# The third layer's residual, split: half of the columns by the vector engine, half by TensorE

## The edit

In the third layer the product of tap 5 is made in two halves of 384 columns. The first half goes into the `spread` buffer, and the vector engine adds the first half of `kept` to it into slot 6; the second half goes straight into slot 6. The second half of `kept` is added to `acc` by TensorE with the identity, after its add of the second half of slot 8, at the fifth tap of the next tile. The fetch into `kept` now also waits for that matmul.

```diff
--- before.py
+++ after.py
@@ -208,6 +208,8 @@
         sum_step = sem("sum_step")
         acc_ready = sem("acc_ready")
         residual_joined = sem("residual_joined")
+        residual_added = sem("residual_added")
+        half_ready = sem("half_ready")
         pair_ready = sem("pair_ready")
         leaky_done = sem("leaky_done")
         tile_done = sem("tile_done")
@@ -315,7 +317,7 @@
 
         @block.sync
         def _(sp):
-            for primed in (normed_ready, product_ready, tile_done, leaky_done, low_ready, conv_stored, residual_joined, columns_done, x_in,
+            for primed in (normed_ready, product_ready, tile_done, leaky_done, low_ready, conv_stored, residual_joined, residual_added, columns_done, x_in,
                            pair_ready, *stored, *paired):
                 sp.sem_inc(primed, PRIMED)
             sp.sem_inc(sum_step, SUM_PRIMED)
@@ -427,12 +429,14 @@
                 def fetch(i):
 
                     sp.wait_ge(residual_joined, im * TILES + i - 1 + PRIMED)
+                    sp.wait_ge(residual_added, im * TILES + i - 1 + PRIMED)
                     sp.dma_start(kept[:, i % 2, :], y_dram[:, i * TILE:(i + 1) * TILE]).then_inc(kept_in[i % 2], 16)
 
                 sp.wait_ge(product_ready, (im * PER_IMAGE + 2 * TILES) * TAPS + PRIMED)
                 sp.wait_ge(y_out, (im + 1) * (TILES * 16))
                 for i in range(2):
                     sp.wait_ge(residual_joined, im * TILES + PRIMED)
+                    sp.wait_ge(residual_added, im * TILES + PRIMED)
                     sp.dma_start(kept[:, i, :], y_dram[:, i * TILE:(i + 1) * TILE]).then_inc(kept_in[i], 16)
                 piece = 0
                 for i in range(TILES):
@@ -859,7 +863,7 @@
                         for pos, tap in enumerate(order(ddf, i)):
                             buf = (par + pos) % 2
                             slot = (SLOTS_0 if own else SLOTS).get(tap)
-                            if (own and tap in PAIRED) or (ddf == 2 and tap == JOINED):
+                            if own and tap in PAIRED:
                                 dst = psum_rows(spread[buf])
                                 slot = None
                             elif not own and tap == 0:
@@ -894,6 +898,14 @@
                             if split and tap not in PAIRED:
                                 nc.vector.tensor_tensor(out=dst, in0=patch, in1=psum_rows(spread[buf]),
                                                         op=ALU.mult).then_inc(product_ready, 1)
+                            elif ddf == 2 and tap == JOINED:
+                                scale = cf[:, 1, tap:tap + 1]
+                                nc.vector.scalar_tensor_tensor(
+                                    out=psum_rows(spread[buf], 0, 2), in0=patch[:, 0:2, :], scalar=scale,
+                                    in1=psum_rows(spread[buf], 0, 2), op0=ALU.mult, op1=ALU.mult).then_inc(half_ready, 1)
+                                nc.vector.scalar_tensor_tensor(
+                                    out=flat(prod[:, slot, CHUNK:TILE]), in0=patch[:, 2:4, :], scalar=scale,
+                                    in1=psum_rows(spread[buf], 2, 2), op0=ALU.mult, op1=ALU.mult).then_inc(product_ready, 1)
                             else:
                                 nc.vector.scalar_tensor_tensor(
                                     out=dst, in0=patch, scalar=cf[:, min(ddf, 1), tap:tap + 1],
@@ -914,12 +926,11 @@
                                 mean(im, 1)
                                 channel_weigh(im, 1)
                             if ddf == 2 and tap == JOINED:
-                                dve.wait_ge(product_ready, n * TAPS + pos + 1 + PRIMED)
+                                dve.wait_ge(half_ready, im * TILES + i + 1)
                                 dve.wait_ge(kept_in[par], (im * (TILES // 2) + i // 2 + 1) * 16)
-                                if (count := freed(im, ddf, i, SLOTS[JOINED])) is not None:
-                                    dve.wait_ge(sum_step, count)
-                                nc.vector.tensor_tensor(out=flat(prod[:, SLOTS[JOINED], :]), in0=flat(kept[:, par, :]),
-                                                        in1=psum_rows(spread[buf]), op=ALU.add).then_inc(residual_joined, 1)
+                                nc.vector.tensor_tensor(out=flat(prod[:, slot, 0:CHUNK]), in0=flat(kept[:, par, 0:CHUNK]),
+                                                        in1=psum_rows(spread[buf], 0, 2),
+                                                        op=ALU.add).then_inc(residual_joined, 1)
                             if pos == 2 and (second := ahead(ddf, i, 2, more)):
                                 normalise(n + 2, second[0])
                             if ddf == 2 and more:
@@ -1039,6 +1050,10 @@
                     add(SLOTS[7], 0)
                 if tap == 4:
                     add(SLOTS[7], 1)
+                    if ddf == 2:
+                        pe.wait_ge(kept_in[par], (im * (TILES // 2) + i // 2 + 1) * 16)
+                        nc.tensor.matmul(psum_rows(acc, 2, 2), lhsT=ident[:], rhs=flat(kept[:, par, CHUNK:TILE]),
+                                         start=False, stop=False, skip_group_check=True).then_inc(residual_added, 1)
                 if tap == 5:
                     pe.wait_ge(sum_step, added(im, ddf, i + 1))
                     add(par, 0, stop=True)
```

## The program it belongs to

```python
def _ddf_mul(x, cf, sf):                       # each DDF layer
    for t in range(9):
        u, v = t // 3, t % 3
        patch = xp[:, :, u:u + H, v:v + W]     # padded x
        out = out + patch * cf[:, :, t, None, None] * sf[:, t:t + 1, :, :]

# block 0: DDF, leaky ReLU, 3x3 convolution, + x
out = ddf0(x); out = where(out >= 0, out, 0.1 * out)
y = x + conv3x3(out) + bc
# block 1: DDF, ReLU, DDF, + y      (the last two DDFs are layers 2 and 3)
out = relu(ddf1(y))
return y + ddf2(out)                           # "+ y" is the residual that the change touches
```

## Where the time went without the edit

| | before |
|---|---|
| time, median of 3 (lowest to highest) | 13352.09 us (13347.51 to 13352.87) |
| the profiled execution: its time, its span | 13336.68 us, 13334.9 us |
| vector engine (DVE) busy | 12215.0 us (92%) |
| GpSimd (POOL) busy | 11450.7 us (86%) |
| TensorE (PE) busy | 11405.7 us (86%) |
| scalar engine (ACT) busy | 4583.9 us (34%) |
| L898 DVE, products into `prod` from `img_b`, x2688 | 2592.1 us, 1008 ns each |
| L921 DVE, the residual add, x384 | 366.7 us, 955 ns each, 91.9 us idle before them |
| L1001 PE, adds to `acc`, x8640 | 4065.1 us, 555 ns each |
| mean granted TensorE clock | 0.927 |

### Profiler output for the unedited kernel

How to read it: one execution, slowest core, us unless ns; L and a number is a source line. 1 busy time by engine, 2 the same in 40 slices (tenths; PEclk the granted TensorE clock), 3 DMA queues, 4 the chain that set the end, 5 groups by cost and what they waited for, 6 DMA issues and landing times.

```text
span 13334.9 us, 240359 instructions
## 1 busy us (share of the span) xinstructions
PE 11405.7 (86%) x62523; PEld 4017.7 (30%) x62523; DVE 12215.0 (92%) x14926; ACT 4583.9 (34%) x12561; POOL 11450.7 (86%) x6200
## 2 busy tenths in 40 slices
PE   6888988888888898888988888888888888888888
PEld 2332323223232232322323223232232323323233
DVE  7999998999989999999999999999999999999999
ACT  2332423324233242332423334233342333423333
POOL 6888988889888898888988889888898888888888
PEclk9999989999899998999989999899998999989999
DMA  3241422424224242232422314223242232422322
GB/s 69 61 113 50 114 56 64 108 51 115 55 67 106 51 115 52 69 104 53 117 51 69 103 52 117 51 73 100 53 117 49 78 94 55 117 48 79 95 55 88
DMA packets 1189002, 1044.46 MB, mean 78 GB/s; under 512 B 345026, under 2 KB 1088834, under 8 KB 1187522
## 3 DMA queue, kind: packets, MB, share of 16 engines
q1 hardware_dynamic: 1187522, 1027.43, 28.9%
HBM read 401.05 MB, written 471.86 MB: 65 GB/s over the span
## 4 chain that ended last, share of the span: by engine, by line
issue 38%; PE 34%; DVE 12%; POOL 11%; ACT 2%; POOLq 1%; DVEq 1%; SPq 0%; ACTq 0%; DMA 0%
PE acc L1001 17%; POOL prod L488 11%; PE spread L1027 8%; PE acc L1072 7%; DVE prod L898 5%; DVE acc L898 3%; ACT result L562 2%; DVE spread L898 1%; DVE img_a L835 1%; PE p_chain L975 1%; POOLq L481 1%; DVEq L885 0%; PE p_norm L985 0%; DVE prod L810 0%; PE p_norm L990 0%
## 5 line engine op out<-in xcount | busy, mean ns | idle before, releaser
L488 POOL TENSOR_TENSOR prod<-prod 128x768 f32<-128x768 f32 x6192 | 11449.9, 1852 | 1872.3 <-DVE prod L810 863.1
L898 DVE SCALAR_TENSOR_TENSOR prod<-img_a,cf,spread 128x768 f32<-128x768 f32 x5600 | 5457.7, 1009 | 560.9 <-PE spread L1027 502.5
L1027 PE MATMUL spread<-filters,wcopy 54*128 54x384 bf16 x20736 | 3564.0, 347 | 1387.1 <-DVE prod L898 852.0
L1001 PE MATMUL acc<-prod,ident 128*128 128x384 f32 x8640 | 4065.1, 555 | 73.2 <-POOL prod L488 44.5
L1072 PE MATMUL acc<-img_b,wconv 128*64 128x384 f32 (+1 forms) x19200 | 3048.8, 522 | 325.9 <-DVE img_a L835 321.8
L1027 PEld LDWEIGHTS spread<-filters,wcopy 54*128 54x128 bf16 x20736 | 976.3, 93 | 6206.7 <-DVE prod L898 3131.7
L898 DVE SCALAR_TENSOR_TENSOR prod<-img_b,cf,spread 128x768 f32<-128x768 f32 x2688 | 2592.1, 1008 | 60.2 <-PE spread L1027 53.9
L1001 PEld LDWEIGHTS acc<-prod,ident 128*128 128x128 f32 x8640 | 1329.7, 193 | 880.4 <-issue 734.8
L528 ACT ACTIVATE parts<-p_norm 128x192 bf16<-128x192 f32 x1152 | 381.2, 331 | 2749.6 <-PE p_norm L985 2749.3
L1072 PEld LDWEIGHTS acc<-img_b,wconv 128*64 128x64 f32 (+1 forms) x19200 | 919.9, 141 | 1284.3 <-issue 1223.3
L523 ACT ACTIVATE parts<-p_norm 128x192 bf16<-128x192 f32 x1152 | 381.5, 331 | 2648.7 <-DVE p_norm L726 2645.8
(11 more groups left out here) (93 smaller groups left out, 5713.3 us busy)
## 6 DMA issues: line engine op xcount, KB each, us to landing
parts_dram<-parts SPq DMA_DIRECT2D x1152, 144.0 KB, 1.9
img_b<-result SPq DMA_DIRECT2D x1536, 96.0 KB, 2.2
y_dram<-img_a SPq DMA_DIRECT2D x384, 384.0 KB, 2.6
kept<-y_dram SPq DMA_DIRECT2D x384, 384.0 KB, 3.3
result_dram<-result SPq DMA_DIRECT2D x768, 192.0 KB, 3.2
img_a<-in_x SPq DMA_DIRECT2D x330, 384.0 KB, 5.5
filters<-parts_dram SPq DMA_DIRECT2D x2304, 40.5 KB
img_a<-in_x SPq DMA_DIRECT2D x30, 432.0 KB, 6.1
```

The lines of the kernel that those rows point to most:

```text
L488: nc.gpsimd.tensor_tensor(out=total, in0=total, in1=prod[:, (SLOTS_0 if own else SLOTS)[tap], :], op=ALU.add).then_inc(sum_step, 1)
L898: nc.vector.scalar_tensor_tensor(out=dst, in0=patch, scalar=cf[:, min(ddf, 1), tap:tap + 1], in1=psum_rows(spread[buf]), op0=ALU.mult, op1 ...
L1001: return nc.tensor.matmul(psum_rows(acc, 2 * chunk, 2), lhsT=ident[:], rhs=flat(prod[:, slot, chunk * CHUNK:(chunk + 1) * CHUNK]), start=F ...
L1027: mm = nc.tensor.matmul(psum_rows(spread[(par + pos) % 2], 2 * chunk, 2), lhsT=wcopy[c, tap, :], rhs=flat(filters[c, par, :]), start=True, ...
```

## Expected

The vector engine was taken as busiest in the third layer, with TensorE's gapless chain binding ahead of the sixth product. A 0.6 to 0.8 us delay against 0.5 saved, centre 0.21 on about 370 tiles, added 78 us: 13430 us, range 13350 to 13500.

## Measured

About level: a run takes 0.23% more time than it did.

| | before | after |
|---|---|---|
| time, median (lowest to highest), 14 runs each | 13352.61 us (13345.08 to 13368.61) | 13384.06 us (13363.15 to 13398.54) |
| ratio, 95% interval | | 1.0023 (1.0016 to 1.0030) |
| the profiled execution's span | 13334.9 us | 13383.7 us |
| DVE busy | 12215.0 us | 12107.7 us |
| PE busy | 11405.7 us | 11649.4 us |

The kernel became 31 us slower. The vector engine has 107 us less work and TensorE 244 us more.

A forecast was written before the change was run, and what follows sets the result against it.

The forecast's parts named there:

- the right sign: Whole kernel: predicted slower with chance 0.72, within 0.2% with 0.15, faster with 0.13.
- TensorE's chain has no room ahead of the sixth spread: Third-layer tile: spreads and adds run without a gap; the sixth spread ends 0.04 us before the sixth product starts.
- The matmul's price: Ahead of the sixth spread: the new fp32 matmul starts the sixth product 0.6 to 0.8 us late.
- The halves' gain: Vector engine, third-layer tile: three half-width operations take about 1.65 us instead of 2.15, saving 0.5 us per tile.
- The net: Third-layer tile: plus 0.1 to 0.3 us, centre 0.21, on about 370 tiles, 78 us more.
- the later fetch: Fetch of the kept tile: though later, it is still several us ahead of its use.
- the queue's wait: Experiments' rival one: the fetch, held for the matmul, delays the sync engine's queue and costs the gain; no chance given.
- GpSimd set the tile: Experiments' rival two: GpSimd's five adds, 5 x 1.9 us, set the third-layer tile, stopping it at 9.48 us; no chance given.

The follow-up runs named there:

- the matmul alone: Kernel before plus one more fp32 TensorE matmul at the fifth tap of each third-layer tile, vector work and fetch unchanged: 13618.29 us against 13338.67, ratio 1.0208.
- the halves alone: Changed kernel without TensorE's new matmul and the fetch's wait for it, leaving out the second half's residual: 13156.74 us, ratio 0.9865 of the kernel before.

## Review

### Why the prediction of a slower kernel had the sign right and the size wrong

The main cause of the outcome: in a steady third-layer tile the cost and the saving cancel. A "spread" is TensorE's copy of a tap's spatial filter into PSUM, and the sixth product of a tile, the one that is now made in halves, needs the sixth spread. TensorE's new matmul stands ahead of it and delays the sixth product by 0.64 us (from 4.97 to 5.62 us in the tile). The three half-width operations give back 0.63 us (1.52 us to the seventh product instead of 2.15). The tile takes 9.91 us instead of 9.90. Each was shown alone: with the matmul alone the tile took 10.54 us and the kernel 13618 us against 13339; with the halves alone 9.27 us and 13157 us.

So the 31 us that the kernel lost are not the loss that was forecast, and the right sign was luck. The steady net of 0.016 us a tile makes 5 us over the 304 tiles from the second to the twentieth of each image. The rest lies where the forecast had nothing, as the last two points below say.

- **That TensorE's chain has no room ahead of the sixth spread: right.** The prediction read 0.04 us of slack between the end of the sixth spread and the sixth product. The trace after shows 0.59 us of idle time there, 222 us in all; with the matmul alone it is 0.59 us too. With the matmul moved behind the sixth spread, and the fetch of the kept tile moved to the end of the sync engine's step, the idle time was gone and the kernel took 0.9973 of the time before.
- **The matmul's price, 0.6 to 0.8 us: at its lower end.** It measured 0.64 us, and the sum used about 0.7. The 0.84 us row (from an add to the next spread) holds the change from one kind of matmul to the other; a like matmul right behind costs less. The Trainium skill's page "FP8 and Floating Point Precision", section "TensorE Precision Notes", has true fp32 take four passes through the array. By that, as an estimate, 384 columns x 4 at 2.4 GHz are 0.64 us; the trace agrees.
- **The halves' gain, 0.5 us: too small, and this is the step that failed.** The prediction counted 0.55 us from start to start for each of the three, 1.65 us in all; they take 1.52 us and save 0.63. Measured are 0.53 and 0.52 us for the two half products, and 0.47 for the half add, an operation of another kind. The add was there to be scaled from its own full-width row, 955 ns: it measures 547 ns at half width. The Trainium skill's page "VectorE: DVE Perf Modes", section "The TRN2 errata", gives (N + 151) / 0.96 ns for an fp32 tensor_tensor, 957 and 557 ns as estimates for 768 and 384 columns; the trace has 955 and 547, so it agrees within 10 ns.
- **The net, 0.21 us a tile or 78 us: wrong.** It is the difference of two numbers of like size, so 0.13 us too little on the saving and some 0.06 us too much on the cost used it up: it came out at 0.01 to 0.02 us. The time, 13384 us, was inside the range of 13350 to 13500, but the change was 31 us and not 78.
- **That the later fetch costs nothing, being several us ahead of its use: true of the kept tile, wrong of what stands behind it.** The fetch waits in the sync engine's queue, ahead of result stores, input pieces and the filter parts. In 200 us of one image's third layer the queue stood 8 times for the new matmul, 17.3 us in all, and the parts landed 5.2 us after issue instead of 2.0. The third layer's tiles 2 to 20 took 27 us more than before in all, although the median tile was almost unchanged. With the fetch last in the sync engine's step 17 of these 27 us were gone, and the third layer as a whole took 26 us less, in one profiled execution each; the medians, 1.0023 and 1.0017 of the time before, differ that way but have overlapping intervals.
- **Where the rest of the 49 us between the two profiled executions lies.** The third layer's first tile, which has the halves and no matmul, gained 10 us. Tiles 2 to 20 lost 27, the last tile with the turn to the next image 10, the first layer's first tile 9, and the rest of the first two layers 13. In the first layer's first tile stands the matmul of the last tile, with no halves to pay for it, and at TensorE's low clock: there it took 1.49 us in the image shown below. The 13 us were not tested, and the difference between profiled executions is larger than the 31 us between medians.

The rivals: had the queue's wait been what ate the gain, moving the fetch to the end of the step would alone have brought about 13170 us; it brought 13365. Had GpSimd set the tile, it couldn't have fallen below the 9.48 us counted for its five adds; with the halves alone it fell to 9.27. There GpSimd had no idle time left and took 9.36 us a tile, so it is the next limit.

### What to carry to other kernels

Moving work off the busiest engine pays only by what the other engine can take at that very point of its own chain; look at the matmul just before the operation's start in the timeline, and move the added one behind it: here that, with the queue mended, turned 1.0023 into 0.9973. A new wait in a queue that works in order is a cost for everything behind it, so put the waiting transfer last. Where a forecast is the difference of a cost and a saving of like size, scale each from its own kind of operation and say that the sign is open.

### What the runs showed of the hardware that was not expected

- **The turn of the vector engine's loop over images.** From the last product of an image to the memset that opens the next the engine idles for nothing that the profile shows, and it idles longer where its loop body holds the half operations; before, and after (timeline, one turn):

```profile
5876.35 0.22 DVE L844 MEMSET img_b<- 64x192 f32 x1 [1.80 <-issue]
```

```profile
5891.53 0.22 DVE L848 MEMSET img_b<- 64x192 f32 x1 [2.31 <-issue]
```

  With the halves alone it was 2.3 us in each of the 14 turns (32.0 us), with the matmul alone 1.9 at most (23.5 us), as before (23.6 us): for the most part it goes with the vector engine's own code. Not wholly: with the matmul one tap later it was 2.44 to 2.49 us, and the vector engine's code is that of the changed kernel.

- **An operation on 13 columns that became seven times as long.** With the halves alone this scaling of a small tile, in the third layer's 21st tile, took 1.72 us in the median, where in the other kernels it takes 0.23. Before, then with the halves alone (one line's durations, min/median/max ns):

```profile
L750 DVE TENSOR_SCALAR weighted<-w,edges x16: 226/230/234, 72.9 to 12464.9; 128x13 f32<-128x13 f32 x16
```

```profile
L752 DVE TENSOR_SCALAR weighted<-w,edges x16: 234/1720/1796, 71.4 to 12292.7; 128x13 f32<-128x13 f32 x16
```

  The traces show what it met. Before it falls into a gap between two of GpSimd's adds; with the halves alone GpSimd has fallen behind, and one of its adds is already running. Before, then with the halves alone (timeline):

```profile
5832.95 0.23 DVE L750 TENSOR_SCALAR weighted<-w,edges 128x13 f32<-128x13 f32 x1
5833.12 1.81 POOL L488 TENSOR_TENSOR prod<-prod 128x768 f32<-128x768 f32 x1 [0.57 <-DVE prod L898]
```

```profile
5749.19 1.80 POOL L490 TENSOR_TENSOR prod<-prod 128x768 f32<-128x768 f32 x1
5749.31 1.71 DVE L752 TENSOR_SCALAR weighted<-w,edges 128x13 f32<-128x13 f32 x1
```

  In all 15 long cases (1.34 to 1.80 us) an add was running when the scaling started, and the scaling ended 0.03 us after that add, however much of it was left. Some other small operations do the same: `cf_sq`, on nine columns, takes 0.17 us, and after the change 1.12 to 1.14 us in the 15 cases that start during an add, ending 0.03 us after it. The 768-column products, with one source in PSUM, keep their 1.0 us beside GpSimd's adds. That the vector operation waits for the add is read from these times; no run varied it by itself.

- **TensorE's clock at the image's turn.** Behind the idle time there the same matmul takes nearly twice as long. In the window from 5891 to 5902 us after the change the granted clock was 0.53, near the lower level of 1.2 GHz (before, from 5876 to 5886 us, 0.66; the stretch at the lower level differs from one image to the next in both kernels), and the new matmul took 1.49 us instead of 0.81 (timeline):

```profile
5897.34 1.65 PE L1012 MATMUL acc<-prod,ident 128*128 128x384 f32 x2
5898.78 1.49 PE L1055 MATMUL acc<-kept,ident 128*128 128x384 f32 x2
```

  The Trainium skill's page "TensorE: Matmul & The Clock Gate", Part 1, has the array's clock at half after idling. The trace agrees as far as it goes: TensorE had idled 2.42 us just before this stretch, and within that idle time the granted clock went from 1.00 (5890.5 to 5891.4 us) to 0.50 (5891.5 to 5892.8 us). Its last add before the idle time (from 5889.55 us) took 0.91 us, at a clock of 1.00.
